# Staging the first loads of a transformer layer in nine buffers, with key evictions and token casts reordered

**Profile.** One profiled execution on the slowest core, in us unless ns is written; L12 is line 12 of the kernel. 1 busy time (PEld: TensorE's weight loads), 2 busy tenths in 40 slices (PEclk: granted clock), 3 DMA queues, 4 the chain that ended last, 5 costly groups with the idle time before them and its releaser, 6 DMA issues.

```text
span 3606.5 us, 50168 instructions; the slowest of 8 cores (3568.7 to 3606.5 us)
## 1 busy us (share of the span) xinstructions
PE 3460.9 (96%) x15832; PEld 1557.8 (43%) x16096; DVE 2297.4 (64%) x2913; ACT 1747.9 (48%) x1644; POOL 144.3 (4%) x93
## 2 busy tenths in 40 slices
PE   6999999999999999997799999999999999999998
PEld 2444444444444443443344444444444444444444
DVE  2336888888888887787456656566566554526352
ACT  2008999999999999222334334334334321001010
POOL 0220000000000000222000000000000000000000
PEclk8999999999999999999899999999999999999999
DMA  8511232211111113667799897998898658678783
GB/s 257 170 59 33 59 74 59 51 36 39 36 39 36 36 34 129 169 167 189 217 232 242 222 256 202 260 233 237 222 264 211 177 171 287 233 264 275 247 286 118
DMA packets 514974, 588.64 MB, mean 163 GB/s; under 512 B 353696, under 2 KB 452384, under 8 KB 485792
## 3 DMA queue, kind: packets, MB, share of 16 engines
q1 hardware_dynamic: 509728, 560.25, 54.2%
q0 software_dynamic: 4992, 25.17, 4.1%
HBM read 430.02 MB, written 111.28 MB: 150 GB/s over the span
## 4 chain that ended last, share of the span: by engine, by line
PE 71%; DVE 8%; DMA 8%; SPq 4%; issue 4%; ACT 3%; POOL 1%; DVEq 0%; ACTq 0%; POOLq 0%
PE pS L1106 16%; PE pV L987 12%; PE pS L968 11%; PE pS L1140 8%; PE pV L1106 8%; PE pM L887 6%; PE pV L1140 4%; SPq L619 2%; DMA wT<-wqi 2%; PE pS L863 2%; PE pS L848 2%; DMA xt<-x_own 1%; DMA slab<-w2T_d 1%; DMA hraw<-h_d 1%; DVE hraw L1568 1%
## 5 line engine op out<-in xcount | busy, mean ns | idle before, releaser
L1744 ACT ACTIVATE pring<-pS,betaM 128x1024 bf16<-128x1024 f32 x1024 | 1097.0, 1114 | 87.9 <-PE pS L968 76.9
L1106 PE MATMUL pS<-xqT,wT 128*128 128x512 bf16 x3703 | 826.6, 380 | 50.8 <-DMA wT<-wqi 37.9
L968 PE MATMUL pS<-qh,k_fm 128*128 128x512 bf16 x1994 | 597.9, 379 | 7.1 <-ACT pring L1744 2.4
L987 PE MATMUL pV<-pring,v_tm 128*128 128x512 bf16 x2012 | 595.3, 379 | 9.8 <-DVE pvraw L1312 7.6
L1106 PEld LDWEIGHTS pS<-xqT,wT 128*128 128x128 bf16 x3776 | 369.6, 98 | 498.1 <-issue 58.8
L1106 PE MATMUL pV<-xqT,wT 128*128 128x512 bf16 x1816 | 408.1, 379 | 5.1 <-DMA wT<-wqi 3.0
L1140 PE MATMUL pS<-slab,hq 128*128 128x512 bf16 x1848 | 404.5, 380 | 4.3 <-DMA slab<-w2T_d 4.3
L887 PE MATMUL pM<-xo,wq 128*128 128x512 bf16 x1007 | 376.5, 380 | 3.1 <-DMA wq<-wqb 1.9
L1368 DVE TENSOR_TENSOR tree<-pring 128x2048 bf16<-128x2048 bf16 x256 | 312.2, 1220 | 34.3 <-ACT pring L1744 22.5
L987 PEld LDWEIGHTS pV<-pring,v_tm 128*128 128x128 bf16 x2048 | 198.1, 98 | 252.9 <-issue 22.4
L968 PEld LDWEIGHTS pS<-qh,k_fm 128*128 128x128 bf16 x2048 | 194.9, 97 | 259.1 <-issue 120.6
(11 more groups left out here) (118 smaller groups left out, 2670.9 us busy)
## 6 DMA issues: line engine op xcount, KB each, us to landing
wraw<-w SPq DMA_DIRECT2D x88, 1024.0 KB, 6.4
slab<-w2T_d SPq DMA_DIRECT2D x128, 704.0 KB, 10.9
w2raw<-w SPq DMA_DIRECT2D x16, 2816.0 KB, 12.5
h_d<-hst SPq DMA_DIRECT2D x176, 256.0 KB, 5.1
hraw<-h_d SPq DMA_DIRECT2D x32, 1408.0 KB, 9.5
stg<-xb SPq DMA_DIRECT2D x32, 1024.0 KB, 6.2
w2T_d<-w2Ts SPq DMA_DIRECT2D x16, 1408.0 KB, 8.2
wq<-wqb POOLq DMA_DIRECT2D x32, 512.0 KB, 5.4
```

Of the source, the lines that this page charges most:

```text
L968: i = e.matmul(m.pS[k % 2][:, th * 512:(th + 1) * 512], key, m.qh[n % 2][:, th * 512:(th + 1) * 512], start=True, stop=True)
L987: i = e.matmul(m.pV[:, th * 512:(th + 1) * 512], val, m.pring[:, sl + th * 512:sl + (th + 1) * 512], start=(j == 0), stop=(j == NS - 1))
L1106: i = e.matmul(pGU[s % 3][:, gu * 512:(gu + 1) * 512], m.wT[p % 2][gu][:, c * 128:(c + 1) * 128], m.xqT[:, c * T + k * 512: c * T + (k + 1 ...
L1744: e.activation(m.pring[:, (k % 12) * TG:(k % 12 + 1) * TG], m.pS[k % 2][:], AF.Exp, bias=m.betaM[n % 2][:, kb:kb + 1], scale=1.0).then_inc ...
```

**Starting point.**

| | before |
|---|---|
| median of 3 runs | 3603.16 us (3600.6 to 3603.17) |
| profiled execution | 3608.17 us |
| its span, slowest core | 3606.5 us |
| spans of the 8 cores | 3568.7 to 3606.5 us |
| TensorE busy | 3460.9 us (96%) |
| ScalarE, VectorE busy | 1747.9 us (48%), 2297.4 us (64%) |

**Computes.**

```python
q = (x @ wq.T + bq).reshape(B, T, H, D)
k = (x @ wk.T + bk).reshape(B, T, KV, D)
v = (x @ wv.T + bv).reshape(B, T, KV, D)
...
p = jax.nn.softmax(scores + mask, axis=-1)
out = jnp.einsum('bkgts,bskd->btkgd', p, v).reshape(B, T, C)
x = _layernorm(x + out @ wo.T + bo)
x = _layernorm(x + _L0_ffn_ref(x, w_gate_up, w_down))
```

**Modification.** Six more staging buffers are laid over memory that is not yet in use: two over the values, four over token slots 2 and 3. The first 18 loads rotate through nine buffers, the next 10 through five, the last 12 through three. The first value-weight load is issued ahead of the four constants. ScalarE evicts the keys of block 0 after the first value-weight cast instead of after all four. VectorE casts the first tokens of block 1 before it evicts the values of block 0, the second right behind them, and the other two after the remaining norms. Two casts wait for buffers that lie where they write.

```diff
@@ -160,6 +160,11 @@
         self.v_tm = at("v_tm", R2 + 32768, NS * KVD, BF16)
         self.stg = [at(f"stg{i}", R3 + i * 8192, 2048, F32)
                     for i in range(3)]
+
+        self.stg += [at(f"stg{3 + i}", R2 + 32768 + i * 8192, 2048, F32)
+                     for i in range(2)]
+        self.stg += [at(f"stg{5 + i}", 32768 + i * 8192, 2048, F32)
+                     for i in range(4)]
         self.wkb = at("wkb_s", R3 + 24576, 8192, BF16)
         self.wvb = at("wvb_s", R3 + 40960, 8192, BF16)
         self.bvb = at("bvb", R3 + 57344, KVD, F32)
@@ -383,7 +388,7 @@
     tile_done = {p: step_of[p, 3] + 1 for p in range(NI)}
 
 
-    ld_st = m.sems("ld_st", 3)
+    ld_st = m.sems("ld_st", 9)
     ld_const = m.sem("ld_const")
     ld_tab = m.sem("ld_tab")
     ld_wq = m.sems("ld_wq", 2)
@@ -499,11 +504,21 @@
         return 2 * cc if what == "k" else 8 + cc
 
 
+
+    st_buf = ([i % 9 for i in range(18)] + [i % 5 for i in range(10)] +
+              [i % 3 for i in range(12)])
+    st_before, st_count, last_in = [], [], {}
+    for i, b in enumerate(st_buf):
+        st_before.append(last_in.get(b))
+        st_count.append(st_buf[:i + 1].count(b))
+        last_in[b] = i
+
+
     def sync(e):
         def stage(what, o, cc, src):
             i = st_index(what, o, cc)
-            if i >= 3:
-                j = i - 3
+            j = st_before[i]
+            if j is not None:
                 if j >= 12:
                     e.wait_ge(v_x, j - 8 + 1)
                 elif j >= 8:
@@ -512,8 +527,8 @@
                     e.wait_ge(v_x, j // 2 + 1)
                 else:
                     e.wait_ge(a_wkv, j // 2 + 1)
-            e.dma_start(out=m.stg[i % 3][:], in_=src).then_inc(
-                ld_st[i % 3], 16)
+            e.dma_start(out=m.stg[st_buf[i]][:], in_=src).then_inc(
+                ld_st[st_buf[i]], 16)
 
         def load_x(o, cc):
             stage("x", o, cc, m.xb_d[hblk[o], cc])
@@ -522,13 +537,14 @@
         for cc in range(4):
             stage("k", 0, cc, m.wk_d[cc])
             load_x(0, cc)
+        stage("v", 0, 0, m.wv_d[0])
         e.dma_start(out=m.bk[:], in_=m.bk_d).then_inc(ld_const, 16)
         e.dma_start(out=m.bq[:], in_=m.bq_d).then_inc(ld_const, 16)
         e.dma_start(out=m.beta[:], in_=m.beta_d).then_inc(ld_const, 16)
         e.dma_start(out=m.bvb[:],
                     in_=bass.AP(m.bv_d.tensor, m.bv_d.offset,
                                 [[0, 128], [1, KVD]])).then_inc(ld_const, 16)
-        for cc in range(4):
+        for cc in range(1, 4):
             stage("v", 0, cc, m.wv_d[cc])
         for cc in range(4):
             load_x(1, cc)
@@ -1166,14 +1182,17 @@
 
         def cast_x(o, cc):
             i = st_index("x", o, cc)
-            e.wait_ge(ld_st[i % 3], 16 * (i // 3 + 1))
+            e.wait_ge(ld_st[st_buf[i]], 16 * st_count[i])
+            if o in (2, 3) and cc == 0:
+
+                e.wait_ge(v_x, 4 * o if o == 2 else 4 * o - 2)
             if o >= 4 and cc == 0:
                 e.wait_ge(p_v, 4 * (o - 4) + 4)
                 if o == 4:
                     e.wait_ge(p_k, 4)
             e.tensor_copy(m.xo[:, (o % 4) * 8192 + cc * 2048:
                                (o % 4) * 8192 + (cc + 1) * 2048],
-                          m.stg[i % 3][:]).then_inc(v_x, 1)
+                          m.stg[st_buf[i]][:]).then_inc(v_x, 1)
 
         def reduce_kn(o, kv):
             e.wait_ge(p_kn, o * 4 + kv + 1)
@@ -1235,17 +1254,19 @@
                 -1.1, m.beta[:, g * NS:(g + 1) * NS], ALU.mult,
                 ALU.add).then_inc(v_qb, 1)
 
-        for o in range(2):
-            for cc in range(4):
-                cast_x(o, cc)
-            if o == 0:
-                reduce_kn(0, 0)
-                reduce_kn(0, 1)
-                e.wait_ge(ld_const, 64)
-                for tt in range(4):
-                    values_out(0, tt)
-                reduce_kn(0, 2)
-                reduce_kn(0, 3)
+        for cc in range(4):
+            cast_x(0, cc)
+        reduce_kn(0, 0)
+        reduce_kn(0, 1)
+        cast_x(1, 0)
+        e.wait_ge(ld_const, 64)
+        for tt in range(4):
+            values_out(0, tt)
+        cast_x(1, 1)
+        reduce_kn(0, 2)
+        reduce_kn(0, 3)
+        cast_x(1, 2)
+        cast_x(1, 3)
         for kv in range(KV):
             cast_x(2, kv)
         for tt in range(4):
@@ -1709,16 +1730,19 @@
 
         def cast_w(what, cc, dst):
             i = st_index(what, 0, cc)
-            e.wait_ge(ld_st[i % 3], 16 * (i // 3 + 1))
-            e.activation(dst[:, cc * 2048:(cc + 1) * 2048], m.stg[i % 3][:],
-                         AF.Identity, bias=0.0, scale=1.0).then_inc(a_wkv, 1)
+            e.wait_ge(ld_st[st_buf[i]], 16 * st_count[i])
+            e.activation(dst[:, cc * 2048:(cc + 1) * 2048],
+                         m.stg[st_buf[i]][:], AF.Identity, bias=0.0,
+                         scale=1.0).then_inc(a_wkv, 1)
 
         for cc in range(4):
             cast_w("k", cc, m.wkb)
-        for cc in range(4):
-            cast_w("v", cc, m.wvb)
+        cast_w("v", 0, m.wvb)
         e.wait_ge(ld_const, 64)
         for o in range(8):
+            if o == 1:
+                for cc in range(1, 4):
+                    cast_w("v", cc, m.wvb)
             for kv in range(KV):
                 ks = m.k_fm[:, kv * S + hblk[o] * 512:
                             kv * S + (hblk[o] + 1) * 512]
```

**After the run.** Change in run time: -0.39%.

| | before | after |
|---|---|---|
| median, runs of the same comparison | 3605.94 us | 3590.74 us |
| ratio, 95% interval | | 0.9961 (0.9949 to 0.9973) |
| span of the profiled execution, slowest core | 3606.5 us | 3587.8 us |
| spans of the 8 cores | 3568.7 to 3606.5 us | 3552.0 to 3587.8 us |
| TensorE busy on that core | 3460.9 us (96%) | 3472.8 us (97%) |

The ratio is worth 14.1 us of 3605.94 (9.7 to 18.4). Disturbed executions are left out of every ratio here, which is why the ratios and not the medians are read. A single pair of spans says less: cores of one execution differ by over 30 us among themselves. The last row of the table is the sharper measure: it is the start of TensorE's first value matmul of block 1, read in each core's timeline and averaged over the eight.

A forecast was written before the change was run, and what follows sets the result against it. In the first 82 us, transfers and the order of two other engines were taken to bound TensorE. Block 1 values starting near 70 us, 12 us sooner, turn 3603 into 3591 us, range 3584 to 3599.

The forecast's parts named there:

- The wait for the banks: Block 0 keys, evicted behind four value-weight casts: TensorE stands 5.42 us until 48.94 us; with the change, evicted near 39 us.
- The sum: Block 0 values end near 55 us, 64 key matmuls take 14 us, block 1 values start near 70 us, 12 us sooner.
- The token casts: Block 1 token casts stand behind the value evictions, so TensorE stands 2.95 us more at 66.86 us.
- The transfers: First eight loads come no sooner (DMA 0.98 busy, 20 to 40 us); from 40 to 60 us, at 0.76, transfers wait for buffers.
- The first value weight: Block 0: first value-weight load, ahead of the four constants, starts its matmuls about 3 us before 39.95 us.
- The carry: From the block 1 values, at 82.11 us, TensorE is all but gapless; the gain is how much sooner that point comes.
- The rival: Deeper queue delays constants and first pair, shifted cores collide in later weight stream: about 3608 us; slower by over 0.2%: 0.04.

**Why the prediction was right.**

The change made the kernel 14.1 us faster (ratio 0.9961, interval 0.9949 to 0.9973) where 12 us were forecast, and the mechanism was the one forecast. The main cause is the order of ScalarE: the keys of the first 512 tokens are evicted behind one cast of the value weights instead of four, so that TensorE no longer waits for their PSUM banks. That order alone, put into the kernel before, brought the start of the next block's values from 81.6 to 72.4 us, 9.2 of the 14.4 us that the whole change gains there; taking it alone out of the whole change put the start back from 67.2 to 77.4 us. Added one by one with three buffers, the steps are 9.2 us for the keys, 3.5 us for the token casts (68.9 us) and 1.0 us for the early first value weight (67.9 us), the last within the scatter.

**The wait for the banks.** The prediction read that TensorE stood 5.42 us for the first two keys' banks, behind four casts of which the last had to wait for its transfer, and that the matmuls behind such a hole ran at half pace (by its row, 8 in 3.57 us, 0.45 us each, where it wrote 0.43). In the eight cores before, this wait was 5.4 to 8.5 us, 6.8 us on average, and 8 matmuls behind it took 3.57 us instead of 1.89 us on the core that was read, at a granted clock of 0.50 from 48.9 to 52.5 us (the lower level, 1.2 GHz). In the whole change six cores show no such wait, and the other two 0.72 and 1.14 us. The mean granted clock of that core from 40 to 60 us went from 0.68 to 1.00 (all of it at the upper level, 2.4 GHz). The sum was a little pessimistic: it had the values of the first 512 tokens end near 55 us, one slow stretch included, and 64 key matmuls take 14 us, which add up to 69 us and were written as 70. On that core there was no slow stretch, the values ended at 53.1 us, the key matmuls took 13.8 us, and the next values started at 67.2 us.

The Trainium skill says, in "Perfetto Trace Analysis", section "Optimizing Tensor Performance", that independent matmul groups should rotate through different PSUM banks so that the eviction of one overlaps the matmuls of the next. The trace agrees: after the change the key evictions, from 37.80 us, run beside the first value matmuls, from 38.05 us. It also adds a condition: this kernel rotated through six banks all along, and still stood 5.42 us, because the evictions stood late in their engine's program order. Whether more banks would have hidden that wait without the new order was not tried.

**The token casts.** That the next block's first key matmuls stood 2.95 us because VectorE evicted values and reduced norms first was read rightly. With the casts put back behind that work, the hole of 2.95 us returned on all eight cores and the next block's values started 2.9 us later (70.1 against 67.2 us).

**The transfers.** The prediction left the first eight loads where they were, since the DMA engines were 0.98 busy; the fourth token cast came at 31.54 us after 31.11 us. It also said that from 40 to 60 us, at a DMA share of 0.76, the transfers waited for buffers, and that the change could fill this room; there it leaned a little on the buffers. More buffers do fill it, but for nothing: with nine buffers alone, the DMA share from 60 to 70 us rose from 0.24 to 0.99, TensorE worked the same 7.05 us in that window, and the time was 1.0007 of before (0.9994 to 1.0020). With all orders changed and only three buffers the kernel took 0.9964 of before (0.9951 to 0.9977), as good as the whole change. So the deeper staging is worth nothing that these runs resolve: the next block's values start at 67.9 us with three buffers and at 67.2 us with nine.

**The first value weight.** Loaded ahead of four small constants, it was to start its matmuls about 3 us before 39.95 us. The first value matmul moved from 39.2 to 36.7 us on average, 2.5 us. Little of it arrives: undoing it among the other orders, with three buffers, cost 1.0 us, within the scatter of the cores. The rows suggest two reasons, neither of them tested alone. On seven of the eight cores TensorE's last wait of more than 0.3 us before the next block's values is now for the second value weight, and its cast starts at 39.9 us on average, as before (40.0 us). And the constants, now behind one more load of 1 MB, are themselves waited for.

**The carry.** The forecast took it that all that is gained at the start of the block 1 values reaches the end, since TensorE has almost no gaps behind it. Averages of the eight cores: 14.4 us there, 14.4 us at the first exponential of the attention, 13.7 us at the last, and 14.1 us in the timed runs.

**The rival.** The prediction's rival, in which a deeper queue delays the constants and the first pair of chunks, and the shifted cores collide in the later weight stream, showed in one part only. The first pair was not delayed: the first token cast starts at 10.9 to 12.7 us in the eight cores, and started at 11.1 to 12.5 us before. The gain was not lost in the later stream. But the last constant lands at 36.9 us on average where it landed at 34.1 us, and on five cores ScalarE stands 1.0 to 2.3 us for it before it evicts the keys; the two cores on which TensorE still waited for the banks are among them. It was not the deeper queue: with nine buffers alone this constant landed at 32.9 us, and with three buffers and the first value weight loaded ahead of it at 37.4 us, against 33.6 us with that load behind it. The key eviction reads only one of the four constants, yet waits for all; what a wait for that one alone would give was not tried.

**What to carry to other kernels.**

When an engine with a fixed program order waits for a transfer, look at what stands behind that wait: work whose inputs are long there, and for which another engine is waiting, belongs ahead of it. A DMA share that sinks in the middle of a load phase is not proof that more buffers would help; ask first who frees the buffers and what the stage's last wait is, since here a change of order filled the transfers with the same three buffers, and nine buffers without it filled them to no use. To split a gain of 0.4 per cent among its parts, time a marker close behind the stage on every core: it scatters by some 2 us, the whole time by far more.

**What was not expected of the hardware.**

With seven to nine loads of 1 MB outstanding, the issue of small loads on SyncE became slow. Timeline of SyncE on core 0 after the change (start, duration, line, load):

```profile
6.31 0.71 SPq L530 DMA_DIRECT2D stg<-wvb  x1
7.06 0.70 SPq L541 DMA_DIRECT2D bk_s<-bkT  x1
7.80 2.51 SPq L542 DMA_DIRECT2D bq_s<-bqT  x1
10.36 2.53 SPq L543 DMA_DIRECT2D beta_s<-beta  x1
12.93 3.08 SPq L544 DMA_DIRECT2D bvb<-bv_r  x1
```

Before, with three outstanding at most, the last of these took 0.65 us to issue on this core; over the eight cores it is 2.1 to 3.2 us against 0.4 to 0.7 us. It goes with the buffers and not with the order: with nine buffers alone this issue took 2.7 to 3.4 us in the eight cores, with all orders and three buffers 0.45 to 0.74 us. The number outstanding alone is not the whole of it, since `bk_s`, issued with nine outstanding, took 0.70 us; what slows the issue is not shown. No cost of it shows here: the last constant landed at 36.9 us on average after the slow issue, and at 37.4 us with three buffers and the quick one.
